# Reordering the first loads and projections of a graph-attention kernel: one part of the second weight chunk moves ahead of the last third of x

**Profile.** The page is one execution under the profiler, slowest core; times in us unless marked ns, Lnnn a source line. Parts: engine busy times, 40 slices in busy tenths (PEclk is TensorE's granted clock), DMA queues, the critical chain, the costliest instruction groups (busy, mean ns, idle before and its releaser), DMA issues.

```text
span 91.6 us, 2420 instructions; the slowest of 8 cores (89.4 to 91.6 us)
## 1 busy us (share of the span) xinstructions
PE 82.5 (90%) x776; PEld 71.7 (78%) x776; DVE 62.7 (68%) x283; ACT 68.4 (75%) x249; POOL 61.2 (67%) x76
## 2 busy tenths in 40 slices
PE   5985499999999999999999999999999999899600
PEld 5954378778989988988888899899989988889500
DVE  0071564925976590446986799799996999789840
ACT  5241833999997999689998879799999699346330
POOL 3000006789954999997899979797407999884740
PEclk9999999999999999999999999999999999999995
DMA  1988999999720000000000000000000200222233
GB/s 13 271 158 209 273 297 262 272 301 395 269 95 13 0 0 0 0 0 0 7 0 0 0 4 7 4 4 0 0 7 0 86 0 20 73 86 89 86 136 121
DMA packets 4156, 8.14 MB, mean 89 GB/s; under 512 B 432, under 2 KB 2480, under 8 KB 4144
## 3 DMA queue, kind: packets, MB, share of 16 engines
q1 hardware_dynamic: 4144, 8.00, 29.2%
HBM read 6.42 MB, written 1.57 MB: 87 GB/s over the span
## 4 chain that ended last, share of the span: by engine, by line
PE 61%; POOL 16%; DMA 8%; issue 5%; DVE 3%; SPq 2%; ACT 1%; POOLq 1%
PE ps_proj L366 12%; PE ps_proj L368 11%; PE ps_proj L367 11%; PE ps_probsT L441 9%; DMA neg_scores<-x_turned 8%; PE ps_scores L429 7%; POOL rstd L297 5%; PE ps_proj L380 5%; PE ps_o L448 3%; POOL xT_lo L286 3%; POOL shift L301 2%; POOL var_eps L292 2%; PE ps_proj L463 2%; POOL z L306 2%; POOL folded L254 1%
## 5 line engine op out<-in xcount | busy, mean ns | idle before, releaser
L611 ACT ACTIVATE probs<-neg_scores,neg_max 128x128 f32<-128x128 f32 x96 | 37.3, 396 | 1.7 <-DVE neg_max L772 1.5
L772 DVE CUSTOM_DVE_ANT_0 neg_scores<-ps_scores,adj_sb 128x128 f32<-128x128 f32 x96 | 21.1, 286 | 6.3 <-PE ps_scores L429 6.3
L611 ACT ACTIVATION_READ_ACCUMULATOR probs<-neg_scores,neg_max 128x1 f32 x96 | 18.7, 195 | 0.0
L620 ACT ACTIVATE probsT<-ps_probsT 128x512 f32<-128x512 f32 x24 | 14.2, 591 | 5.9 <-PE ps_probsT L441 5.9
L366 PE MATMUL ps_proj<-w_hi,xT_hi 128*128 128x384 f32 x48 | 17.3, 361 | 0.3 <-POOL xT_lo L286 0.3
L254 POOL TENSOR_TENSOR folded<-neg_scores 128x512 f32<-128x512 f32 x12 | 15.5, 1296 | 2.3 <-DVE neg_max L772 2.3
L368 PE MATMUL ps_proj<-w_lo,xT_hi 128*128 128x384 f32 x48 | 16.2, 337 | 0.0
L367 PE MATMUL ps_proj<-w_hi,xT_lo 128*128 128x384 f32 x48 | 16.1, 336 | 0.0
L441 PE MATMUL ps_probsT<-ident,probs 128*128 128x128 f32 x96 | 14.7, 276 | 0.0
L441 PEld LDWEIGHTS ps_probsT<-ident,probs 128*128 128x128 f32 x96 | 11.4, 140 | 2.3 <-issue 0.8
L269 POOL TENSOR_TENSOR w_lo<-folded,w_hi 128x768 fp32r<-128x768 f32 x1 | 1.8, 1842 | 13.1 <-ACT w_hi L593 13.1
(11 more groups left out here) (78 smaller groups left out, 153.9 us busy)
## 6 DMA issues: line engine op xcount, KB each, us to landing
xb<-x_rows SPq DMA_DIRECT2D x2, 768.0 KB, 16.9
out<-z SPq DMA_DIRECT2D x8, 192.0 KB, 1.9
neg_scores<-x_turned SPq DMA_DIRECT2D x3, 256.0 KB, 3.5
neg_scores<-w_qk SPq DMA_DIRECT2D x6, 128.0 KB, 6.5
x_raw<-x_turned SPq DMA_DIRECT2D x1, 768.0 KB, 14.1
probsT<-w_v SPq DMA_DIRECT2D x1, 576.0 KB, 9.1
z<-w_o SPq DMA_DIRECT2D x1, 576.0 KB, 14.8
adj_sb<-adj SPq DMA_DIRECT2D x2, 256.0 KB, 11.2
```

What stands on the lines that cost most here:

```text
L611: ex = act.activation(probs[:, s % PROBS, j, :], neg_scores[n][:, h, :], ACT.Exp, bias=neg_max[n][:, h:h + 1], scale=-1.0, accum_out=prob_ ...
L620: act.activation(probsT[:, s % PROBS_T, :, :].rearrange("p j n -> p (j n)"), ps_probsT[:, :], ACT.Copy).then_inc(pT_done, 1)
L772: op = dve.tensor_tensor_reduce(neg_scores[n][:, h, :], ps_scores[j][:, i * N:(i + 1) * N], adj_sb[:, G, :], -2.0, NEG_INIT, ALU.add, ALU.min,
```

**Starting point.**

| what | us |
|---|---|
| median of 3 runs | 92.52 (92.51 to 92.78) |
| the profiled execution | 93.39 |
| span of its slowest core, core 6 | 91.6 |
| span of its fastest core, core 2 | 89.4 |
| TensorE busy, core 6 | 82.5 (90%) |
| ScalarE busy | 68.4 (75%) |
| VectorE busy | 62.7 (68%) |
| GpSimd busy | 61.2 (67%) |
| dummies start, on core 6 | 1.04 |
| first real matmul | 5.12, after 0.21 idle |
| first matmul of part (0, 1) | 7.85, after 1.11 idle |
| first matmul of part (0, 2) | 10.65, after 1.17 idle |

**Reference program.**

```python
q = (x @ Wq.T).reshape(b, n, 12, 32)          # x: (64, 128, 384)
k = (x @ Wk.T).reshape(b, n, 12, 32)
v = (x @ Wv.T + bv).reshape(b, n, 12, 32)
scores = einsum('bqhd,bkhd->bhqk', q, k) * 384 ** -0.5 + 2 * adj[:, None]
scores = where(any(scores != 0, -1), scores, -inf)
p = nan_to_num(softmax(scores, -1))
out = einsum('bhqk,bkhd->bqhd', p, v).reshape(b, n, 384)
x = layernorm(x + out @ Wo.T + bo, eps=1e-5)
```

**Change tried.** The loads, the rounding, the subtraction and the matmuls of part (1, 0), that is chunk 1's weights for the first third of x, move ahead of those of the last third of x and of part (0, 2). Part (1, 1) is multiplied before the first scores, in the place where (1, 0) was. The dummies go from ten to eight. VectorE's order now has the subtraction for (1, 0) before the last third of x, so that the one for (1, 1) comes right behind the copy of k (`keep_k(0, 0)`).

```diff
-WARM = 10
+WARM = 8
...
+    w_parts = [(0, 0), (0, 1), (1, 0), (0, 2), (1, 1), (1, 2)]
...
         def w_count(t, c):
-            return CK * t + c + 1
+            return w_parts.index((t, c)) + 1
...
-            for c in range(CK):
-                load_x0(c)
-                load_w(0, c)
-            for c in range(CK):
-                load_w(1, c)
+            load_x0(0)
+            load_w(0, 0)
+            load_x0(1)
+            load_w(0, 1)
+            load_w(1, 0)
+            load_x0(2)
+            load_w(0, 2)
+            load_w(1, 1)
+            load_w(1, 2)
...
-                pe.wait_ge(*(w_third_split, 1) if t == CK - 1 else (w_split, w_count(t, CK - 1)))
+                pe.wait_ge(*(w_third_split, 1) if t == CK - 1 else (w_split, len(w_parts)))
...
             project_first(0, 0)
             project_first(0, 1)
+            project_first(1, 0)
             project_first(0, 2)
-            project_first(1, 0)
+            project_first(1, 1)
             scores(0)
-            project_first(1, 1)
             project_first(1, 2)
             turn_probs(0)
...
             w_high_part(0, 1)
+            w_high_part(1, 0)
             x0_high(2)
             w_high_part(0, 2)
-            w_high_part(1, 0)
             w_high_part(1, 1)
...
             w_low(0, 1)
+            w_low(1, 0)
             x0_low(2)
             w_low(0, 2)
-            w_low(1, 0)
             keep_k(0, 0)
             w_low(1, 1)
             w_low(1, 2)
```

**Estimate beforehand.** The prediction took the slowest core's wait for the last third of x as the bound. 92.52 + 0.5 + 0.3 = 93.3 us, stated as 93.2 because x's delay may be partly hidden; range 92.5 to 93.8.

**Outcome.** The kernel now needs 1.9% more time.

The changed kernel is slower. Against the kernel before, timed in the same rounds on one chip, the ratio is 1.0194 (95% interval 1.0130 to 1.0259): its executions took 93.74 to 94.67 us, those of the kernel before 92.14 to 92.78 us. On two other chips, met later, the kernel before itself takes about 94.4 us, and a repeat of the change on one of them showed no difference (0.9988, 0.9947 to 1.0030).

The account below looks back on a forecast made before the run.

Parts of the forecast that it names:

- a later landing of x: At the load of x's last third: 128 KB put in front makes x land an estimated 0.5 us later.
- late low weights: Ahead of the first scores: low weights for (1, 1) come behind the copy of k, adding 0.3 us.
- part (1, 0) slips into the wait for the last third of x: On TensorE ahead of (0, 2): 1.45 us of matmuls of (1, 0) move into the wait for x.
- the landing goes one to one into the end: Core 2 against core 6: x's last third lands 2.04 us sooner and the span is 2.2 us shorter.
- (1, 0) pays nothing back behind the scores: Scores stay 2.9 us behind (0, 2), since (1, 1) takes its place; TensorE then waits some 1.4 us for exponentials.
- the two dummies are free: At TensorE's start: dropping two dummies changes nothing, since the first real matmul waits for its weights.

Follow-up runs that it names:

- the first experiments: Four runs on one chip: changed kernel with old matmul order, low weights ahead of k, or ten dummies; kernel before with new load order. Kernel before: 92.53 us.
- one line of the kernel before moved: Kernel before with VectorE's copy of k put ahead of the subtraction for (1, 0), on the second chip: ratio 1.0041 (1.0006 to 1.0075).

**Why the prediction was right in its direction and wrong in its size.**

The forecast was slower, 93.2 us with a range to 93.8; it measured 1.94% slower, and the executions lie at 93.7 to 94.7 us. The change was forecast to cost 0.5 us through a later landing of x and 0.3 us through late low weights. By the time it cost about 1.8 us.

The main cause: chunk 1's part (1, 0) is written ahead of (0, 2) on TensorE, and (1, 1), with its late low weights, ahead of the first scores, so two parts instead of one delay the first exponentials, on which everything after hangs. Part (0, 2) starts 2.7 to 2.8 us behind (0, 1) on all eight cores, which is the matmuls of (0, 1) and (1, 0) and nothing else. With the old order of matmuls put back, and all else of the change kept, the ratio fell from 1.0194 to 1.0050.

Before the change many cores had next to no wait to fill. On core 0 of the kernel before, (0, 2) follows (0, 1) after 1.46 us, the length of its six matmuls:

```profile
8.43 0.47 PE L380 MATMUL ps_o<-xT_hi,w_hi 128*128 128x512 f32 x1 [0.66 <-ACT w_hi L589]
...
9.89 0.39 PE L380 MATMUL ps_o<-xT_hi,w_hi 128*128 128x512 f32 x1
```

- The step that failed: that part (1, 0) slips into the wait for the last third of x, and so costs nothing ahead of (0, 2). That wait, 1.17 us, was read on core 6 alone, the slowest core of an execution of 93.39 us where the median is 92.52. By the starts of the parts, the eight cores waited 0.40 us on average behind (0, 1), three of them not at all, and core 2, from which the forecast took that the landing goes one to one into the end, 0.17 us. Part (1, 0) takes 1.36 us. It fills a gap of 0.40 and pushes (0, 2) back by the rest, 0.96. On average (0, 2) started at 10.27 instead of 9.45 us, 0.82 later, since (0, 1) happened to be 0.13 earlier.
- The term of 0.5 us for 128 KB of weights loaded ahead of x took the place of this. x did land later, by 0.2 to 0.3 us on average in four traces and by 0.5 in the one with ten dummies, but in the trace of the change no core's (0, 2) waits for it. The new load order alone measured 1.0015 (0.9989 to 1.0041). Where TensorE is still at (1, 0) when the data are there, the two delays don't add.
- The term of 0.3 us for low weights of (1, 1) behind the copy of k was right in kind and a little small: the distance from (0, 2) to the scores went from 2.90 to 3.30 us on average, 0.4 us. With the low weights put ahead of the copy it was 2.81, and the ratio 1.0114; with this delay alone in the kernel before, on another chip, it was 3.37 and the ratio 1.0041.
- That (1, 0) pays nothing back behind the scores, since (1, 1) takes its place ahead of them, held: TensorE idles 1.27 us ahead of the first turning of exponentials on all eight cores, where 1.4 was forecast. With (1, 1) behind the scores the idle time went, and turning started at 16.66 instead of 17.61 us, traced on another chip.
- That the two dummies are free, since the first real matmul waits for its weights, was again read on core 6: on five of the eight cores before it starts at 5.32 or 5.33 us, right behind the last dummy. It was not refuted: with ten dummies in the changed kernel the distances from (0, 1) on were the same on seven of eight cores, and the kernel took 93.81 and 93.86 us.
- The sum of the path, from (0, 1) to the turning, is 8.93 us before and 10.14 after, 1.21 us: 0.18 with loads, order of rounding and dummies, 0.55 for (1, 0) ahead of (0, 2), 0.48 for the low weights. The time says 1.8 us. Part of the rest is which executions were profiled: the change's was its fastest (93.74), the one before a long one (93.39). Over the executions behind the ratios, the mean span of the eight cores is 91.7 us for the change and 90.2 for the kernel before in the first experiments, 1.5 apart; and the slowest core lies 0.8 us above that mean in the change and 0.6 before, which makes 1.7 of the 1.8. Why the spans are 1.5 apart and the traced paths 1.2 was not shown.
- Slack is gone too: before, a core whose weights for (0, 1) came late made it up in the wait for x (turning came 8.3 to 9.8 us behind (0, 1)). In the change this is 10.06 to 10.17 on all cores, so each delay of those weights goes into the end.

This holds where the kernel before takes 92.5 us. On two other chips it takes about 94.4 us, at a lower mean granted clock (0.95 to 0.98 on most cores). On one of them the change was timed again: 94.2 us, ratio 0.9988, though its path was as long as on the first chip. No trace of the kernel before was kept there, so what it loses there is read from two of its variants: in their traces, cores with a stretch of 11 us or more at a granted clock near 0.81 took some 1.5 to 2 us longer from the turning to the end than cores without.

**What to carry to other kernels.**

Before you fill a wait with work, read the wait on every core, and set its mean against the length of the work: the profile shows the slowest core of one execution, and its wait can be that core's bad luck. Here work put ahead of the instruction that waits was paid in full by every core whose data were early. When a part of a chain changes places with another, follow its helpers on the other engines too: one subtraction that slid behind a copy of 0.7 us put the first scores 0.4 to 0.5 us later.

**What the runs showed of the hardware.**

The end hung on the start: 73.7 to 74.1 us from the first turning to the end on all sixteen core records of the traces of the kernel before and of the change, though the cores differ by up to 2 us at the turning.

The same kernel took 92.5 us on one chip and 94.3 to 94.4 us on two others. There, with one line of the kernel before moved, core 7 had a granted clock of 0.81 of the full 2.4 GHz from about 17 to 28 us, with TensorE busy for 3.79 of the 4.00 us from 12 to 16 and without a gap from 16, and 1.00 again at 30 us with TensorE still busy all the time. Core 6 fell with it, cores 4 and 5 only at about 24 us, cores 0 to 3 not at all. With (1, 1) behind the scores, on the third chip, cores 2 and 3 had 0.81 to 0.84 from 24 to 40 us and then 1.00, TensorE busy without a gap throughout, and cores 0 and 1 of the same die kept 1.00.

The Trainium skill, "TensorE: Matmul & The Clock Gate", section "Seeing it yourself", tells of a limiter that takes the whole die to 13/16 of its clock under dense matmuls on several of its cores, and holds it while the load lasts. The 0.81 agrees with 13/16. Two things do not agree in these two traces: cores of one die fell apart from each other, and the full clock came back while TensorE was as busy as before. In the traces of the change and of the first four experiments, and of the kernel before, the mean granted clock of every core was 0.98 or above.
